# Causal attention on one core: the per-row score maximum replaced by an upper bound from the norms of Q and K

## The edit

Phase 1 goes, and with it its scores, the row maxima and the transposes. In its place stands the bound |q|·max|k|, which no score can exceed. Ahead of the attention stage, for each of the 8 key heads, ScalarE squares K, four matmuls with a column of ones sum the squares of 512 keys each into one row, VectorE takes the maximum, and ScalarE stores half its logarithm. Before each group, `mk_nmx` makes the row for the group two further on: ScalarE squares Q, one matmul sums over the partitions, and Ln, a multiplication by 0.5 and Exp with the head's K term as bias give the bound, which VectorE negates into `nmxT_sb`. Phase 2 is `mk_ph2`: the same matmuls, now one group after another with nothing between; the scores have four PSUM banks in place of three.

```diff
+    for H in range(NKVH):
+        asq = do("scalar", lambda e, H=H: e.activation(
+            knsq[:, :], k_sb[:, H * S:(H + 1) * S], AF.Square, bias=0.0, scale=1.0),
+            inc="sA", waits=(("sKV", KVTOT), ("sT", kn_pe)))
+        for kcb in range(S // 512):
+            do("tensor", lambda e, kcb=kcb: e.matmul(
+                PA[0:1, 0:512], ones_bf1[:, 0:1], knsq[:, kcb * 512:(kcb + 1) * 512],
+                start=True, stop=True),
...
+            vprev = do("vector", lambda e, kcb=kcb, H=H: e.reduce_max(
+                stats[0:1, 24:25] if kcb == 0 else stats[0:1, 25:26],
+                PA[0:1, 0:512], axis=AX.X), inc="sV", waits=(("sT", pe_n),))
...
+    stbank = [dict(ap=PB[:, 0:512], exp=0), dict(ap=PB[:, 512:1024], exp=0),
+              dict(ap=PC[:, :], exp=0), dict(ap=PD[:, :], exp=0)]
+    sums_ap = PA[:, 512:1024]
...
+    def mk_nmx(g):
+        asq = do("scalar", lambda e, hg_=hg_, qp_=qp_, par=par: e.activation(
+            qsq[par][:, :], q_sb[qp_][:, hg_ * 512:(hg_ + 1) * 512], AF.Square,
+            bias=0.0, scale=1.0),
+            inc="sA", waits=(("sQL%d" % qp_, qhist_g[g]), ("sT", qn_pe[par]),
+                             ("sA", KN_A), ("sV", qn_chain[0])))
+        do("tensor", lambda e, par=par: e.matmul(
+            PA[0:1, 0:512], ones_bf1[:, 0:1], qsq[par][:, :],
+            start=True, stop=True), inc="sT",
+           waits=(("sA", asq),))
+        qn_pe[par] = cnt("sT")
+        aln = do("scalar", lambda e: e.activation(
+            nrow_f[0:1, :], PA[0:1, 0:512], AF.Ln, bias=0.0, scale=1.0),
+            inc="sA", waits=(("sT", qn_pe[par]),))
+        am = do("scalar", lambda e: e.mul(nrow_f[0:1, :], nrow_f[0:1, :], 0.5),
+                inc="sA", waits=(("sA", aln),))
+        ae = do("scalar", lambda e, H=H: e.activation(
+            nrow_f[0:1, :], nrow_f[0:1, :], AF.Exp,
+            bias=stats[0:1, 16 + H:17 + H], scale=1.0),
+            inc="sA", waits=(("sA", am),))
+        nr = do("vector", lambda e, g=g: e.tensor_scalar_mul(
+            nmxT_sb[g % 4][0:1, :], nrow_f[0:1, :], -1.0),
+            inc="sV", waits=(("sA", ae), ("sT", nmxT_used[g % 4])))
...
-                        do("tensor", lambda e, hg=hg, qtl=qtl, H=H, k0=k0, n=n,
-                           off=off, qp=qp: e.matmul(
-                               PA[:, k0 - off: k0 - off + n],
-                               q_sb[qp][:, hg * 512 + qtl * 128: hg * 512 + (qtl + 1) * 128],
-                               k_sb[:, H * S + k0: H * S + k0 + n],
-                               start=True, stop=True),
...
-                        vm = do("vector", lambda e, wd=wd, cix=cix: e.reduce_max(
-                            stats[:, cix:cix + 1], PA[:, 0:wd], axis=AX.X, negate=True),
-                            inc="sV", waits=(("sT", pe_sc),))
...
-                do("tensor", lambda e, gp=gp, qtl=qtl: e.matmul(
-                    PA[0:1, 896:1024],
-                    nmx_bf[:, gp * 4 + qtl:gp * 4 + qtl + 1], ident[:, :],
-                    start=True, stop=True),
-                   inc="sT", waits=(("sV", vc), ("sT", nmxT_used[gp])))
...
+        for hg in range(NQH):
+            g = tb * NQH + hg
+            while next_nmx[0] < NG and next_nmx[0] <= g + 2:
+                gn = next_nmx[0]
...
+                mk_nmx(gn)
+                next_nmx[0] += 1
+            mk_ph2(g)
```

More of the change, by code:

```diff
@@ L154, in build_program @@
     nmxT_sb = [al(f"nmxT_sb{i}", [1, 512], BF16, offset=S0 + 12288 + i * 1024)
+               for i in range(4)]
+    recT_sb = [al(f"recT_sb{i}", [1, 512], F32, offset=S0 + 16384 + i * 2048)
                for i in range(2)]
-    recT_sb = [al(f"recT_sb{i}", [1, 512], F32, offset=S0 + 14336 + i * 2048)
-               for i in range(2)]
-    nmx_bf = al("nmx_bf", [128, 8], BF16, offset=S0 + 18432)
+    knsq = al("knsq", [128, S], BF16, offset=S0 + 20480)
+    qsq = [al(f"qsq{i}", [128, 512], BF16, offset=S0 + 20480 + 2 * S + i * 1024)
+           for i in range(2)]
+    nrow_f = al("nrow_f", [1, 512], F32, offset=S0 + 20480 + 2 * S + 2048)
     wslot = [al(f"wslot{i}", [128, 4096], BF16, offset=S0 + i * 8192) for i in range(5)]
@@ L429, in build_program @@
     VT_A, VT_V = cnt("sA"), cnt("sV")
[L430 to L433, removed]
+    ALPHA = float(1.0 / np.sqrt(np.float64(D)))
+    kn_pe = VT_T
+    for H in range(NKVH):
+        asq = do("scalar", lambda e, H=H: e.activation(
+            knsq[:, :], k_sb[:, H * S:(H + 1) * S], AF.Square, bias=0.0, scale=1.0),
+            inc="sA", waits=(("sKV", KVTOT), ("sT", kn_pe)))
+        vprev = 0
+        for kcb in range(S // 512):
+            do("tensor", lambda e, kcb=kcb: e.matmul(
+                PA[0:1, 0:512], ones_bf1[:, 0:1], knsq[:, kcb * 512:(kcb + 1) * 512],
+                start=True, stop=True),
+               inc="sT", waits=(("sA", asq), ("sV", CONSTV), ("sV", VT_V),
+                                ("sA", VT_A),
+                                ("sV", vprev) if vprev else ("sV", 0)))
+            pe_n = cnt("sT")
+            vprev = do("vector", lambda e, kcb=kcb, H=H: e.reduce_max(
+                stats[0:1, 24:25] if kcb == 0 else stats[0:1, 25:26],
+                PA[0:1, 0:512], axis=AX.X), inc="sV", waits=(("sT", pe_n),))
+            if kcb > 0:
+                vprev = do("vector", lambda e: e.tensor_tensor(
+                    stats[0:1, 24:25], stats[0:1, 24:25], stats[0:1, 25:26],
+                    op=ALU.max), inc="sV", waits=(("sV", vprev),))
+        kn_pe = cnt("sT")
+        va = do("vector", lambda e: e.tensor_scalar_mul(
+            stats[0:1, 24:25], stats[0:1, 24:25], ALPHA * ALPHA),
+            inc="sV", waits=(("sV", vprev),))
+        al_ = do("scalar", lambda e, H=H: e.activation(
+            stats[0:1, 16 + H:17 + H], stats[0:1, 24:25], AF.Ln, bias=0.0, scale=1.0),
+            inc="sA", waits=(("sV", va),))
+        do("scalar", lambda e, H=H: e.mul(
+            stats[0:1, 16 + H:17 + H], stats[0:1, 16 + H:17 + H], 0.5),
+            inc="sA", waits=(("sA", al_),))
+    KN_A = cnt("sA")
+    stbank = [dict(ap=PB[:, 0:512], exp=0), dict(ap=PB[:, 512:1024], exp=0),
+              dict(ap=PC[:, :], exp=0), dict(ap=PD[:, :], exp=0)]
+    sums_ap = PA[:, 512:1024]
     NPB = 6
     pbuf_user = [0] * 6
-    nmxT_used = [0, 0]
+    nmxT_used = [0, 0, 0, 0]
+    nmx_ready = [0, 0, 0, 0]
+    qn_pe = [0, 0]
+    qn_chain = [0]
     bcast_used = [0, 0]
@@ L442, in build_program @@
     aspill = [0, 0]
-    pend_ph2 = [None]
     pe_tb_done = {}
@@ L448, in build_program @@
     qload[0] += 16
+    NG = TBS * NQH
+    def mk_nmx(g):
+        tb_, hg_ = divmod(g, NQH)
+        H = hg_ // 4
+        qp_ = tb_ % 2
+        par = g % 2
+        asq = do("scalar", lambda e, hg_=hg_, qp_=qp_, par=par: e.activation(
[20 more added lines that the diff above has]
+            inc="sV", waits=(("sA", ae), ("sT", nmxT_used[g % 4])))
+        qn_chain[0] = nr
+        nmx_ready[g % 4] = nr
@@ new lines, in mk_ph2, with emit_pv @@
+    def mk_ph2(g):
+        tb_, hg_ = divmod(g, NQH)
+        H = hg_ // 4
+        qp_ = tb_ % 2
+        gp = g % 4
+        sp = g % 2
+        nkc = tb_ * 4 + 4
+        pvb = pvbank[g % 2]
+        pend_pv = []
+        def emit_pv(kc, pb, j0, cw):
+            wpv = (("sA", stbank[kc % 4]["exp"]),)
+            if kc == 0:
+                wpv = wpv + (("sV", pvb["free"]), ("sA", bc_last[0]))
+            do("tensor", lambda e, kc=kc, H=H, pb=pb, j0=j0, cw=cw, nkc=nkc,
+               a=pvb["ap"]: e.matmul(
+                   a[:, j0 * 128: j0 * 128 + cw],
+                   vtm[:, kc * 1024 + H * 128: kc * 1024 + (H + 1) * 128],
+                   ptb[pb][:, j0 * 128: j0 * 128 + cw],
+                   start=(kc == 0), stop=(kc == nkc - 1)),
+               inc=None, waits=wpv)
+            do("tensor", lambda e, kc=kc, pb=pb, j0=j0, cw=cw, nkc=nkc:
+               e.matmul(sums_ap[0:1, j0 * 128: j0 * 128 + cw], ones_bf1[:, 0:1],
+                        ptb[pb][:, j0 * 128: j0 * 128 + cw],
+                        start=(kc == 0), stop=(kc == nkc - 1)),
+               inc="sT")
+            pbuf_user[pb] = cnt("sT")
+        for kc in range(nkc):
+            j0 = max(0, kc - tb_ * 4)
+            cw = 512 - j0 * 128
+            diag = kc >= tb_ * 4
+            bk = stbank[kc % 4]
+            pb = kc % NPB
+            wts = ()
+            if kc == 0:
+                wts = (("sV", nmx_ready[gp]), ("sV", CONSTV),
+                       ("sKV", KVTOT), ("sT", VT_T))
+            if bk["exp"]:
+                wts = wts + (("sA", bk["exp"]),)
+            do("tensor", lambda e, kc=kc, j0=j0, cw=cw, H=H, hg_=hg_, qp_=qp_,
+               a=bk["ap"]: e.matmul(
+                   a[:, j0 * 128: j0 * 128 + cw],
+                   k_sb[:, H * S + kc * 128: H * S + (kc + 1) * 128],
+                   q_sb[qp_][:, hg_ * 512 + j0 * 128: hg_ * 512 + 512],
+                   start=True, stop=False),
+               inc=None, waits=wts)
+            if diag:
```

(136 more changed lines are left out.)

## The program it belongs to

```python
q = _apply_rope(q, cos, sin)              # [B, 2048, 32, 128]
k = _apply_rope(k, cos, sin)              # [B, 2048, 8, 128]
qg = q.reshape(B, S, NUM_KV_HEADS, GROUP, D)
scale = 1.0 / jnp.sqrt(jnp.asarray(D, dtype=x.dtype))
scores = jnp.einsum('bqhgd,bkhd->bhgqk', qg, k) * scale
causal = jnp.tril(jnp.ones((S, S), dtype=bool))
scores = jnp.where(causal[None, None, None, :, :], scores, -1e+30)
probs = jax.nn.softmax(scores, axis=-1)   # exp(s - m) / sum(exp(s - m))
out = jnp.einsum('bhgqk,bkhd->bqhgd', probs, v)
```

## The kernel as it stood

| | before |
|---|---|
| median of 3 timed runs | 11197.05 us (11176.10 to 11393.37) |
| profiled execution | 11117.11 us, span 11115.6 us |
| TensorE busy with matmuls | 6935.0 us (62%) |
| VectorE busy | 2562.9 us (23%) |
| ScalarE busy | 1618.6 us (15%) |
| chain that ended last | TensorE 61%, VectorE 18%, DMA 11%, issue 5%, ScalarE 4% |
| attention stage on the core profiled | from 2350 to 7398 us of the span |

### Profiler output for the unedited kernel

The page is one execution under the profiler, slowest core; times in us unless marked ns, Lnnn a source line. Parts: engine busy times, 40 slices in busy tenths (PEclk is TensorE's granted clock), DMA queues, the critical chain, the costliest instruction groups (busy, mean ns, idle before and its releaser), DMA issues.

```text
span 11115.6 us, 75265 instructions; the slowest of 8 cores (11092.7 to 11115.6 us)
## 1 busy us (share of the span) xinstructions
PE 6935.0 (62%) x24128; PEld 2289.0 (21%) x24128; DVE 2562.9 (23%) x2884; ACT 1618.6 (15%) x2905; POOL 248.1 (2%) x283
## 2 busy tenths in 40 slices
PE   1477777865566666666677777758886115888700
PEld 1233333321111111111111111113332002333300
DVE  3211111023322222222222222210001445000144
ACT  2100000011111111111111111110001221111111
POOL 0011111000000000000000000000000000000000
PEclk5688888965555555555555555559998556999855
DMA  2211221220000000000000000022211222221133
GB/s 84 67 38 37 40 40 38 53 73 7 22 5 5 5 18 3 3 3 3 3 3 3 2 3 2 3 82 46 47 47 61 107 113 69 45 45 45 44 143 140
DMA packets 118364, 443.52 MB, mean 40 GB/s; under 512 B 13665, under 2 KB 87521, under 8 KB 88033
## 3 DMA queue, kind: packets, MB, share of 16 engines
q0 software_dynamic: 16912, 119.74, 6.0%
q10 hardware_dynamic: 12962, 176.18, 4.1%
q1 hardware_dynamic: 88128, 142.78, 3.5%
HBM read 415.78 MB, written 142.61 MB: 50 GB/s over the span
## 4 chain that ended last, share of the span: by engine, by line
PE 61%; DVE 18%; DMA 11%; issue 5%; ACT 4%; another core or an unknown queue 1%; POOL 1%; DVEq 0%; ACTq 0%; POOLq 0%; SPq 0%
PE PB L554 5%; PE PA L487 5%; DVE stats L495 5%; PE PB L355 4%; PE PA L355 4%; DVE recT_sb L603 4%; DMA wq_sb<-wqkv 3%; PE PF L547 3%; PE PE L547 3%; PE PB L837 3%; PE PA L837 3%; PE PB L675 3%; PE PA L675 3%; DVE stats L225 3%; DMA x_t<-xin 3%
## 5 line engine op out<-in xcount | busy, mean ns | idle before, releaser
L495 DVE TENSOR_REDUCE stats<-PA 128x1 f32<-128x1024 f32 (+7 forms) x512 | 507.3, 991 | 2429.0 <-PE PA L487 2428.7
L487 PE MATMUL PA<-k_sb,q_sb 128*128 128x512 bf16 (+3 forms) x1280 | 595.4, 548 | 431.3 <-DVE stats L495 408.8
L554 PE MATMUL PB<-ptb,ones_bf 128*1 128x512 bf16 (+3 forms) x1280 | 662.1, 517 | 0.0
L510 PE MATMUL PA<-ident,nmx_bf 128*1 128x128 bf16 x512 | 134.9, 264 | 777.1 <-DVE nmx_bf L507 777.1
L603 DVE RECIPROCAL recT_sb<-PB 1x512 f32<-1x512 f32 x128 | 428.3, 3346 | 568.5 <-PE PB L554 568.5
L606 PE MATMUL PB<-recT_sb,ones_f 1*128 1x512 f32 x256 | 261.4, 1122 | 460.5 <-DVE recT_sb L603 460.5
L355 PE MATMUL PB<-arena,wq_sb 128*128 128x512 bf16 x2048 | 471.6, 393 | 123.1 <-DMA wq_sb<-wqkv 123.1
L355 PE MATMUL PA<-arena,wq_sb 128*128 128x512 bf16 x2048 | 470.6, 393 | 108.7 <-DMA wq_sb<-wqkv 108.7
L28 ACT CAST nmxT_sb<-PA 1x128 bf16<-1x128 f32 x512 | 130.6, 255 | 1987.0 <-PE PA L510 1987.0
L837 PE MATMUL PB<-wslot,arena 128*128 128x512 bf16 x1344 | 302.2, 384 | 70.9 <-ACT wslot L807 70.9
L547 PE MATMUL PF<-ptb,vtm 128*128 128x512 bf16 (+3 forms) x640 | 344.8, 539 | 0.0
(11 more groups left out here) (186 smaller groups left out, 7481.8 us busy)
## 6 DMA issues: line engine op xcount, KB each, us to landing
x_t<-xin ACTq DMA_DIRECT2D x32, 2048.0 KB, 9.2
wq_sb<-wqkv POOLq DMA_DIRECT2D x48, 1024.0 KB, 9.1
wslot<-wout POOLq DMA_DIRECT2D x32, 1024.0 KB, 17.5
x2s<-ln2tmp SPq DMA_DIRECT2D x16, 2048.0 KB, 6.2
wslot<-wffn POOLq DMA_DIRECT2D x32, 1024.0 KB, 16.6
x_t<-x2s ACTq DMA_DIRECT2D x16, 2048.0 KB
out<-y_t SPq DMA_DIRECT2D x16, 2048.0 KB, 9.7
Qs<-qout_sb SPq DMA_DIRECT2D x128, 128.0 KB, 7.3
```

The lines of the kernel that those rows point to most:

```text
L487: off=off, qp=qp: e.matmul(PA[:, k0 - off: k0 - off + n], q_sb[qp][:, hg * 512 + qtl * 128: hg * 512 + (qtl + 1) * 128], k_sb[:, H * S + k ...
L495: vm = do("vector", lambda e, wd=wd, cix=cix: e.reduce_max(stats[:, cix:cix + 1], PA[:, 0:wd], axis=AX.X, negate=True), inc="sV", waits=(( ...
L510: do("tensor", lambda e, gp=gp, qtl=qtl: e.matmul(PA[0:1, 896:1024], nmx_bf[:, gp * 4 + qtl:gp * 4 + qtl + 1], ident[:, :], start=True, st ...
L554: e.matmul(sums_ap[0:1, j0 * 128: j0 * 128 + cw], ones_bf1[:, 0:1], ptb[pb][:, j0 * 128: j0 * 128 + cw], start=(kc == 0), stop=(kc == nkc ...
```

## Timing with the edit

Faster: a run takes 14.5% less time than it did.

| | before | after |
|---|---|---|
| median of the timed runs | 11192.03 us (10 runs, 11174.45 to 11418.79) | 9758.07 us (9 runs, 9568.27 to 10168.31) |
| ratio, from the quickest runs of each | | 0.855 (95% interval 0.8528 to 0.8573) |
| profiled execution, span | 11115.6 us | 9566.7 us |
| TensorE, VectorE, ScalarE busy | 6935.0, 2562.9, 1618.6 us | 6268.5, 1822.8, 1790.6 us |

By the ratio the kernel takes 14.5% less time.

The account below looks back on a forecast made before the run. TensorE's ordered queue was taken to bound the 5,047 us attention stage. Phase 1's removal (-1,880), the bound (+270) and the K norm prologue (+85) summed to -1,525 us, giving 9,680 us, range 9,200 to 9,900.

Parts of the forecast that it names:

- The removal: Attention stage, TensorE's queue: phase 1's matmuls, transposes and the waits ahead of them, 1,939 us together, go; taken as 1,880 us less.
- The bound: Each group's end: TensorE waits about 1.6 us for copy, Square and hand-over, then sums 0.5 us; 270 us over 128 groups.
- strongest way to the other side: Every attention group: ScalarE's whole chain exposed with a table switch at each function, some 12 us by 128 groups; 11,200 us.
- The prologue of K norms: Serial, for 8 key heads: a Square of about 1.9 us and four rounds near 2 us each; 85 us added.
- The clock: Attention stage: expected to stay at 1.2 GHz, as the same mix of matmuls ran there before; a partial rise saves several hundred us more.

## Looking back

### Why the prediction was right

**The main cause.** TensorE runs its queue in order, and phase 1 sat in that queue: score matmuls into one buffer, a wait until VectorE had reduced it, a transpose. With phase 1 alone taken out of the kernel before, the attention groups (first reciprocal to last) fell from 5025.2 to 3159.3 us, that is by 1,866 us, and the kernel from 11,202 to 9,269 us. Some 1,186 us of that are TensorE's waits for VectorE in the trace of before (408.8 ahead of the score matmuls, 777.1 ahead of the transposes). That such waits lay on the critical path is shown by the kernel before with its maxima taken over 128 columns: 476 us less work on VectorE made the groups 466 us shorter. The score matmuls themselves are about 499 us, measured by adding matmuls of as many columns (one row each) to the changed kernel at an unchanged clock of 0.50. The transposes were 135 us busy. These parts make 1,820 us; about 46 us stay unassigned. For the 700 us or so of the waits that the shorter maxima left standing, the attribution is by that difference and by the trace, not by a run of their own.

**The removal, forecast at 1,880 us, was 1,866 us.** The prediction added the busy time of phase 1's score matmuls and transposes and the idle time ahead of both to 1,939 us, and took off a little because the busy times of matmuls overlap. That step held. It called all of the idle time a wait for VectorE; of the 431.3 us ahead of the score matmuls 408.8 were that.

**The bound, forecast at 270 us, costs 257 us.** With the bound computed only for the first four groups, the attention groups took 3161.4 us against 3418.4. As forecast, only the copy, the Square and the sum are exposed: 4.00 us from the start of the broadcast of the reciprocals, which ends a group, to the next group's scores, where it had been 1.97. Ln, the multiplication and Exp (0.59, 0.63 and 0.72 us) run under the next group's first three score blocks. The prediction's strongest way to the other side, that ScalarE's whole chain stands exposed in every group with a table switch at each function (some 12 us a group), did not come: the whole trace after holds a single table load, in the first layer norm, as the trace before does:

```profile
L232 ACT ACT_TABLE_LOAD x1 | 1.3, 1283 | 17.4 <-DVE stats L230 17.4
```

The Trainium skill, on its page "ScalarE: Activation LUTs", section "Table sets: the hidden batching unit", lists a shipped set that holds both exp and ln; this trace agrees, with one load of 1,283 ns in 9,567 us.

**The prologue of K norms, forecast at 85 us, took 78 us**, from 2326.5 us (first Square of K) to 2404.9 us (end of the eighth head). A term of about 10 us was missing: before the first group TensorE also waits while the first rows of the bound are made one after another, 4.2 us apart (first Square of Q at 2421.4 us, first matmul of the scores at 2431.5). Even so the first reciprocal comes only 65.2 us later than before, because the phase 1 work that stood ahead of it (about 16 us) is gone and because the work ahead of the prologue ended about 8 us earlier in the profiled execution. One thing was overlooked: the first load of Q stands behind the whole prologue in ScalarE's queue, and the prologue does not need it.

```profile
2404.70 0.33 ACTq L485 DMA_DIRECT2D q_sb<-Qs  x1
2421.40 0.63 ACT L496 ACTIVATE qsq<-q_sb 128x512 bf16<-128x512 bf16 x1 [16.52 <-DMA q_sb<-Qs]
```

Issued ahead of the prologue, the load would be hidden under it; that this saves some 16 us is an estimate from this wait, and no run shows it.

**The clock, forecast to stay at 1.2 GHz, stayed there:** granted 0.50 over the whole of the groups after, 0.51 before. The denser stream, with TensorE busy 1083.67 of 1261.73 us (86%) in the last query block, did not raise it. The reason given, that the same mix of matmuls had run at that clock before, does not carry the forecast: the mix had changed, since phase 1's 1,280 full-row score matmuls left it, and with them put back into the changed kernel, read by nobody and waiting for nothing on VectorE, the clock of the last query block rose to 0.78. On the clock the forecast was right in part by luck.

**The sum.** Forecast were -1,880 + 270 + 85 = -1,525 us. Measured were -1,866 for phase 1 and +257 for the bound in the attention groups, +65 ahead of them and -7 behind, -1,551 us, and the profiled spans differ by 1,548.9 us. The ratio of the timed runs, 0.855, stands for some 1,620 us (9,569 / 0.855 = 11,192). The 70 us between the two are scatter of the kernel before and not of the change: its profiled execution took 11,117 us and its quickest ones in later jobs 11,127 to 11,135 us, which is 1,549 to 1,567 us above the 9,568 us after.

### What to carry to other kernels

Where two engines take turns through one buffer inside an in-order queue, count the waits in that queue, not the busy share of the engine waited for: here VectorE, busy 23% of the span, held TensorE for 1,186 us. To price such a phase, take it out alone, and in another run shorten only the other engine's part; the second tells waits from work. When a variant adds matmuls, read the granted clock of each part before reading a cost from its time. When a serial prologue goes in, look at which transfers now stand behind it in the same queue.

### What had not been expected of the hardware

Adding work left the time almost unchanged. With phase 1's 1,280 full-row score matmuls back in the changed kernel, read by nobody, the last query block took 1,087 us against 1,262 without them, at a granted clock of 0.78 against 0.50. With matmuls of the same columns, place and number but one row each (and with other values in them), the same block took 1,473 us at 0.50. In that block TensorE was busy 70% of the time in the kernel before (clock 0.50), 86% in the changed kernel (0.50), 88% with one-row matmuls (0.50) and 84% with full-row ones (0.78); 0.78 is a mean of times at 1.2 and at 2.4 GHz. In one group of that block the granted clock was 1.00 from 5400 to 5414 us, TensorE then stood idle for 3.6 us until the reciprocal was there, and from 5418 to 5429 us the clock was 0.50; from 5434 us it was 1.00 again. A matmul of 512 columns lasted 0.60 us at 0.50 and 0.39 us at 1.00. The granted clock of the four kernels does not follow their busy shares.

The Trainium skill, on its page "TensorE: Matmul & The Clock Gate", section "Part 1: The HAM clock gate (the "warmup" mystery)", says that "the default state is throttled, and activity releases the throttle". Read as busy time, that does not agree with the 0.50 of the changed kernel at 86%; the measurement decides. Why full-row matmuls raised the clock and one-row ones did not stays open, and so does how much the changed kernel would gain at the higher clock.
